# Attention scores computed twice: by queries for the maximum, by keys for the exponentials

## The diff under test

The scores are still computed with the queries on the partitions, but only for the maxima. The maxima go into a padded tile (`shifts`), which TensorE turns in two transposes; VectorE builds queries in which a row that the head doesn't use holds the shift (`qa`), GpSimd builds keys with -1 in that row (`ka`), and a second set of products with the keys on the partitions gives the shifted scores directly. The weights are clipped from below after the exponentials. The PSUM banks are dealt out anew: projections that lay in the four single banks move into the score banks. The loads at the start are reordered, the spreading of the two global scales over the partitions takes one product instead of a transpose and a product, the last batches are rearranged, and some small operations change their engine.

```diff
         TENANTS = {
-            "A": [("XT", 2, "act_xt", 1, 1), ("PV", -1, "dve_o", 1, 1)],
-            "B": [("T2", -1, "act_neg", 4, 3), ("Q", 1, "act_q", 1, 1), ("WO", -2, "dve_x1", 1, 1)],
-            "C": [("T3", -1, "act_neg", 4, 4), ("V", 0, "act_v", 1, 1), ("T0", 0, "act_neg", 4, 1)],
-            "D": [("K", 1, "act_km", 2, 2), ("T1", 0, "act_neg", 4, 2)],
+            "A": [("K", 1, "act_km", 2, 2), ("T0", 0, "act_neg", 4, 1)],
+            "B": [("Q", 1, "act_q", 1, 1), ("T1", 0, "act_neg", 4, 2)],
+            "C": [("T2", 0, "act_neg", 4, 3)],
+            "D": [("XT", 2, "act_xt", 1, 1), ("T3", 0, "act_neg", 4, 4)],
         }
+        BANK_M, BANK_WO, BANK_V, BANK_PV = [ps_s[:, k, :] for k in range(4)]
...
-        def spread_max(eng, earlier):
-            eng.wait_ge(s["dve_part"], earlier + 1)
-            eng.transpose(ps_o[0:1, 256:256 + P], small[:, 0:1], ident[:, :]).then_inc(s["pe_small"], 1)
-            eng.wait_ge(s["dve_part"], earlier + 2)
-            eng.matmul(ps_o[:, 384:385], ones[0:1, :], small[0:1, 1:2],
-                       start=True, stop=True).then_inc(s["pe_small"], 1)
+        def spread_max(eng, nth):
+            eng.wait_ge(s["dve_part"], nth)
+            eng.matmul(ps_o[:, 256:256 + P], ones[:, :], spread_diag[:, :], start=True, stop=True) \
+               .then_inc(s["pe_small"], 1)
...
             def scores(b):
...
-                wait(eng, s["dve_sub"], (b - 1).count(2, 2))
+                wait(eng, s["dve_qa"], (b - 1).count())
+                wait(eng, s["act_v"], (b - 1).count())
+                if (b - 3).there():
+                    wait(eng, s["dve_x1"], (b - 3).count())
+                if (b - 2).there():
+                    wait(eng, s["dve_o"], (b - 2).count())
...
-            def turn_scores(b, m, w, name, at):
-                if not m.there():
-                    return
-                tenant(b, name, at)
-                bank = {"B": BANK_B, "C": BANK_C, "D": BANK_D}[at]
-                wait(eng, s["dve_sub"], m.count(2, 1 + w // 2))
-                for j in range(4):
-                    mm = eng.transpose(bank[:, j * P:(j + 1) * P], sp[:, w, j * P:(j + 1) * P], ident[:, :])
-                mm.then_inc(s["pe_t"], 1)
+            def turn_shifts(b):
+                if not b.there():
+                    return
+                wait(eng, s["dve_m"], b.count())
+                for e in range(2):
+                    at = (P + 16) * e
+                    mm = eng.transpose(BANK_M[:, e * P:(e + 1) * P], shifts[:, at:at + P], ident[:, :])
+                mm.then_inc(s["pe_m"], 1)
+
+            def shifted_scores(b, banks):
+                if not b.there():
+                    return
+                wait(eng, s["pool_ka"], b.count())
+                wait(eng, s["dve_qa"], b.count())
+                if banks is STRIPS:
+                    for w, bank in enumerate("ABCD"):
+                        tenant(b, f"T{w}", bank)
+                for c in range(KC):
+                    for e in range(2):
+                        for w, bank in enumerate(banks):
+                            rows, j = slice(32 * w, 32 * w + 32), 2 * c + e
+                            mm = eng.matmul(bank[:, j * P:(j + 1) * P], ka[b.par][rows, c, e, :], qa[rows, c, e, :],
+                                            start=True, stop=True)
+                mm.then_inc(s["pe_st"], 1)
...
             def step(b):
                 scores(b)
-                turn_scores(b, b - 1, 2, "T2", "B")
-                turn_scores(b, b - 1, 3, "T3", "C")
                 project_keys(b)
...
                 project_queries(b)
...
+                turn_shifts(b)
                 project_values(b)
-                turn_rows(b)
                 project_out(b)
+                if b.i is not None or b.c != -1:
+                    turn_rows(b)
                 weigh(b)
-                turn_scores(b, b, 0, "T0", "C")
-                turn_scores(b, b, 1, "T1", "D")
+                shifted_scores(b, STRIPS)
...
+            def spare_keys(n):
+                wait(eng, s["act_km"], n.count(2, 2))
+                wait(eng, s["pe_st"], (n - 2).count())
+                row = spare_row[:, :, :].rearrange("p c (e o) -> p c e o", o=1).broadcast_to([P, KC, 2, S])
+                eng.tensor_tensor(ka[n.par][:, :, :, :], km[n.par][:, :, :, :], row, ALU.add).then_inc(s["pool_ka"], 1)
...
             def clamp_max(b):
                 if b.there():
                     wait(eng, s["dve_max"], b.count())
-                    eng.tensor_scalar(mc[:, :, :], mx[:, :, :], CLAMP, -CLAMP, ALU.min, ALU.max) \
-                       .then_inc(s["dve_m"], 1)
+                    wait(eng, s["pe_m"], (b - 1).count())
...
+                    to = shifts[:, 16:].rearrange("p (e w r) -> p w r e", e=2, w=4)[:, :, 0:KC, :]
+                    eng.tensor_scalar(to, mx[:, :, :].rearrange("p w (c e) -> p w c e", c=KC), CLAMP, LOW - CLAMP,
+                                      ALU.min, ALU.max).then_inc(s["dve_m"], 1)
 
-            def shift(b, half):
+            def shifted_rows(b):
                 if b.there():
-                    ws = slice(2 * half, 2 * half + 2)
-                    wait(eng, s["dve_m"], b.count())
-                    wait(eng, s["pe_t"], (b - 1).count(4, 2 * half + 2))
-                    m = mc[:, ws, :].rearrange("p w (j o) -> p (w j) o", o=1).broadcast_to([P, 8, P])
-                    eng.scalar_tensor_tensor(
-                        out=sp[:, ws, :].rearrange("p w (j t) -> p (w j) t", j=4),
-                        in0=ps_s[:, ws, :].rearrange("p w (j t) -> p (w j) t", j=4),
-                        scalar=-CLAMP, in1=m, op0=ALU.max, op1=ALU.subtract).then_inc(s["dve_sub"], 1)
+                    wait(eng, s["pe_m"], b.count())
+                    wait(eng, s["pe_st"], (b - 1).count())
...
+                    for e in range(2):
+                        shift = BANK_M[:, e * P:(e + 1) * P].rearrange("p (o t) -> p o t", o=1).broadcast_to([P, KC, P])
+                        rows = eng.scalar_tensor_tensor(out=qa[:, :, e, :], in0=qT[b.par][:, :, :],
+                                                        scalar=own_rows[:, e:e + 1], in1=shift,
+                                                        op0=ALU.mult, op1=ALU.add)
+                    rows.then_inc(s["dve_qa"], 1)
+
+            def clip(b, half, weights):
+                if b.there():
+                    wait(eng, s["act_exp"], b.count(2, half + 1))
+                    eng.tensor_scalar(weights, weights, FLOOR, None, ALU.max).then_inc(s["dve_clip"], 1)
+
+            def clips(b):
+                for half in range(2):
+                    clip(b, half, pT[:, 2 * half:2 * half + 2, :])
...
                 turn_back(b - 2)
-                shift(b, 0)
-                shift(b, 1)
+                clips(b - 1)
+                shifted_rows(b)
```

More of the change, by code:

```diff
@@ L10 @@
+import math
 from contextlib import ExitStack
@@ L31 @@
 CLAMP = 10000.0
+LOW = 60.0
+FLOOR = math.exp(-LOW)
 QMAX = 127.0
@@ L194, in xattn_ffn @@
             km = [sba(f"km{k}", [P, KC, 2, S]) for k in range(2)]
+            ka = [sba(f"ka{k}", [P, KC, 2, S]) for k in range(2)]
+            qa = sba("qa", [P, KC, 2, S])
+            shifts = sba("shifts", [P, 2 * P + 16])
             vaug = [sba(f"vaug{k}", [P, H, 32]) for k in range(2)]
             mx = sba("mx", [P, 4, 4])
-            mc = sba("mc", [P, 4, 4])
-            sp = sba("sp", [P, 4, 512])
             pT = sba("pT", [P, 4, 512])
@@ L287, in xattn_ffn @@
         ROUNDED = {9: 0, 15: 1, 27: 2}
+        STRIPS = [bank[:, :] for bank in ps_g]
+        LATE_STRIPS = [ps_s[:, w, :] for w in range(4)]
         GP = [(1, 3, 4)] * (NG - 1) + [(1, 3)]
@@ L361, in _ @@
             load_ctx(Ix(1))
-            load_x(Ix(2))
+            for b in (2, 3, 4):
+                load_x(Ix(b))
             gate_or_up_load(eng, w_gate, wg_f, "wg_in")
-            load_x(Ix(3))
+            load_x(Ix(5))
+            load_wo()
             gate_or_up_load(eng, w_up, wu_f, "wu_in")
-            load_wo()
-            load_x(Ix(4))
-            load_x(Ix(5))
             down_load(eng)
@@ L541, in step @@
                 scores(b)
-                turn_scores(b, b - 1, 2, "T2", "B")
-                turn_scores(b, b - 1, 3, "T3", "C")
                 project_keys(b)
+                if b.i is None and b.c == 0:
+                    turn_rows(b - 1)
                 project_queries(b)
+                if b.i is None and b.c == 0:
+                    keep_busy(BANK_C, ones[:, :], wq[:, :, :].rearrange("p k c -> p (k c)"), 1)
+                turn_shifts(b)
                 project_values(b)
-                if b.i is None and b.c == 0:
-                    keep_busy(BANK_A, ones[:, :], wq[:, :, :].rearrange("p k c -> p (k c)"), 1)
-                turn_rows(b)
                 project_out(b)
+                if b.i is not None or b.c != -1:
+                    turn_rows(b)
                 weigh(b)
```

(154 more changed lines are left out.)

251 lines of the change are left out of this document (114 added, 137 removed).

## What the kernel has to compute

```python
q = (layernorm(x) @ Wq + bq)      # split into 16 heads of 16
k = (ctx @ Wk + bk)
v = (ctx @ Wv + bv)
attn = clip(einsum('bhqd,bhkd->bhqk', q, k) * 0.25, -10000, 10000)
x = x + (softmax(attn) @ v) @ Wo + bo
z = layernorm(x)
xq = fake_quant(z)                       # scale from the largest |z| of all batches
h = fake_quant(silu(xq @ wq_gate.T) * (xq @ wq_up.T))   # scale from the largest |h| of all
out = x + h @ wq_down.T
```

## Where the time went without the edit

| what | value |
|---|---|
| median of three runs | 370.15 us (368.1 to 371.86) |
| the profiled execution, its time | 368.72 us |
| the profiled execution, its span | 366.7 us |
| mean granted TensorE clock | 0.998 |
| TensorE matmul busy | 345.5 us (94%) |
| VectorE busy | 332.4 us (91%) |
| ScalarE busy | 281.4 us (77%) |
| GpSimd busy | 197.0 us (54%) |

### Its profile

How to read it: one execution, slowest core, us unless ns; L and a number is a source line. 1 busy time by engine, 2 the same in 40 slices (tenths; PEclk the granted TensorE clock), 3 DMA queues, 4 the chain that set the end, 5 groups by cost and what they waited for, 6 DMA issues and landing times.

```text
span 366.7 us, 9820 instructions
## 1 busy us (share of the span) xinstructions
PE 345.5 (94%) x3415; PEld 256.2 (70%) x3415; DVE 332.4 (91%) x594; ACT 281.4 (77%) x530; POOL 197.0 (54%) x355
## 2 busy tenths in 40 slices
PE   6799999999999999999999999999888999977995
PEld 3678888878887887887888888888653434433552
DVE  2679999999999999999999999999985899987997
ACT  2578886898788877878867778876778999939980
POOL 4733566665566665556666565662331757721342
PEclk9999999999999999999999999999999999999999
DMA  7910001110001110001111000000000000000445
GB/s 219 273 61 29 28 27 37 39 30 25 27 27 34 37 36 27 27 28 27 26 37 39 25 11 14 13 20 5 1 3 0 2 0 2 0 1 3 144 143 172
DMA packets 19750, 15.57 MB, mean 42 GB/s; under 512 B 2426, under 2 KB 19452, under 8 KB 19708
## 3 DMA queue, kind: packets, MB, share of 16 engines
q1 hardware_dynamic: 18704, 14.16, 13.0%
q10 hardware_dynamic: 1004, 0.86, 0.8%
HBM read 10.82 MB, written 4.19 MB: 41 GB/s over the span
## 4 chain that ended last, share of the span: by engine, by line
DVE 36%; PE 35%; ACT 10%; issue 10%; DMA 4%; SPq 2%; POOL 1%; DVEq 1%; POOLq 0%; ACTq 0%
DVE mx L995 11%; PE ps_g L498 7%; DVE sp L1010 6%; PE ps_s L486 4%; PE ps_g L516 4%; PE ps_g L473 4%; PE ps_g L440 3%; DVE o L1062 3%; ACT Hb L847 3%; DMA X<-in_x 2%; PE ps_g L639 2%; DVE y L1347 2%; DVE X L1107 2%; DVE stats L1117 2%; PE ps_s L645 2%
## 5 line engine op out<-in xcount | busy, mean ns | idle before, releaser
L722 ACT ACTIVATE pT<-ps_g 128x512 f32<-128x512 f32 x124 | 67.3, 594 | 46.7 <-PE ps_g L498 46.6
L995 DVE TENSOR_REDUCE mx<-ps_s 128x16 f32<-128x2048 f32 x32 | 73.2, 2287 | 5.0 <-PE ps_s L486 3.3
L1010 DVE SCALAR_TENSOR_TENSOR sp<-ps_s,mc 128x1024 f32<-128x1024 f32 x64 | 74.2, 1198 | 0.1
L498 PE MATMUL ps_g<-consts_sb,sp 128*128 128x128 f32 x496 | 67.7, 279 | 0.7 <-ACT vaug L764 0.7
L728 ACT ACTIVATE pT<-pT 128x1024 f32<-128x1024 f32 x62 | 65.6, 1058 | 1.9
L498 PEld LDWEIGHTS ps_g<-consts_sb,sp 128*128 128x128 f32 x496 | 53.2, 141 | 17.0 <-issue 15.7
L908 POOL TENSOR_TENSOR vareps<-mv,eps_sb 128x1 f32<-128x1 f32 x32 | 6.1, 192 | 74.1 <-DVE mv L1087 74.1
L974 POOL TENSOR_TENSOR Hb<-Hb,upc 128x512 f32<-128x512 f32 x23 | 29.0, 1277 | 23.6 <-ACT upc L853 14.8
L486 PE MATMUL ps_s<-km,qT 32*128 32x256 f32 x512 | 36.7, 400 | 0.0
L473 PE MATMUL ps_g<-wo,attnT 128*128 128x256 f32 x124 | 33.1, 389 | 1.4 <-DVE attnT L1071 1.1
L516 PE MATMUL ps_g<-pT,vaug 128*32 128x128 f32 x992 | 33.7, 276 | 0.6 <-ACT xhT L759 0.6
(11 more groups left out here) (185 smaller groups left out, 753.0 us busy)
## 6 DMA issues: line engine op xcount, KB each, us to landing
X<-in_x SPq DMA_DIRECT2D x32, 128.0 KB, 2.3
out<-y SPq DMA_DIRECT2D x15, 256.0 KB, 2.4
ctx<-in_ctxT SPq DMA_DIRECT2D x32, 64.0 KB, 1.8
ctx<-in_ctxT SPq DMA_DIRECT2D x32, 32.0 KB, 2.0
wd_f<-in_w_down SPq DMA_DIRECT2D x1, 704.0 KB, 4.3
wg_f<-in_w_gate SPq DMA_DIRECT2D x1, 640.0 KB, 5.5
wu_f<-in_w_up SPq DMA_DIRECT2D x1, 640.0 KB, 6.1
wq<-in_Wq ACTq DMA_DIRECT2D x1, 256.0 KB, 4.4
```

What stands on the lines that cost most here:

```text
L498: mm = eng.transpose(bank[:, j * P:(j + 1) * P], sp[:, w, j * P:(j + 1) * P], ident[:, :])
L722: eng.activation(pT[:, w, :], bank[:, :], ACT.Relu, scale=-1.0).then_inc(s["act_neg"], 1)
L995: eng.tensor_reduce(mx[:, :, :], ps_s[:, :, :].rearrange("p w (j t) -> p w j t", j=4), AX.X, ALU.max).then_inc(s["dve_max"], 1)
L1010: eng.scalar_tensor_tensor(out=sp[:, ws, :].rearrange("p w (j t) -> p (w j) t", j=4), in0=ps_s[:, ws, :].rearrange("p w (j t) -> p (w j) t ...
```

## Measured

The edit cost 7.9% of the run time.

The changed kernel takes 399.2 us (median of four runs, 398.24 to 400.73) against 369.77 us before; the ratio on record is 1.0786, 95% interval 1.0747 to 1.0825. It is slower. The profiled execution spans 396.4 us against 366.7 us.

What follows compares the result with a forecast made beforehand. TensorE and VectorE were both taken as full; a new order of waits would add 8 to 20 us over some 31 batches, and the two ends give back 4 to 6, from 369.77 us to 377 us, range 363 to 390.

Steps and rivals of the forecast that it cites:

- The rival: In the no-clips experiment: the added VectorE passes lengthen the batch; 1.0 us or more per batch comes back, 358 to 372 us; no chance given.
- the order of waits: Batch loop: shifts and turns of two batches no longer overlap, so a batch goes from 8.03 to 8.3 to 8.7 us.
- its 8 to 20 us for all batches: Batch loop: the longer batches add 8 to 20 us over some 31 batches.
- one line: TensorE after the maximum: values, output projection, weighting, shifted scores and next scores run one after another.
- VectorE's work: Per batch: two shifted copies (2 x 1.196 us) go, two preparations and two clips come; 0.2 us less to 0.6 more.
- the sixteen added products: TensorE, each batch: sixteen more small products, put at 1.1 us.
- TensorE's work: Per batch: sixteen transposes (2 x 1.09 us) go, two transposes (0.3 us) and small products come; about 7.3 us.
- Its idle time: TensorE, each batch: 1.0 to 1.3 us idle, as only key and query projections can run beside the row maximum.
- the banks that are emptied last: Batch loop: the next scores need the PSUM banks that are emptied last, so they stand at the line's end.
- the shorter scale spreads, the earlier weight turns and the reordered loads: Start and end of the kernel: together they give back perhaps 4 to 6 us.

## Review

### Why the direction was right and the size was wrong

The forecast was 377 us, in a range of 363 to 390; the kernel took 399.2 us. The main cause of the slowdown is a wait and not work. In the changed kernel the next batch's scores start only when two lines of work, both released by the row maximum, have ended: one on TensorE (turn of the shifts, values, output projection, weighting, shifted scores) and one on VectorE (clips, row preparation, residual, statistics, turn of the heads). VectorE then waits about 0.8 us per batch for those scores. This made a batch 8.64 us long instead of 7.96 on average, 19.5 us of the 29.7 us lost in the profiled runs. With the value projection moved ahead of the wait and the heads turned earlier, and not one operation fewer, the kernel took 381.5 us instead of 399.2, and its quiet batches, those with little weight work, took 7.81 to 7.83 us, where before the change such a batch took 7.76 to 7.79 and in the changed kernel 8.40. The rival, that VectorE's added clips lengthen the batch, fell for the changed kernel as it stands: without the clips VectorE had 9.1 us less to do in 78 us, the median batch stayed at 8.40 us, and the kernel took 393.5 us.

Point by point:

- The prediction said that a batch would grow to 8.3 to 8.7 us because the order of waits changes. It measured 8.64 us on average (median 8.40), and its 8 to 20 us for all batches held, at the upper end, with 19.5. That one line gave the right length was partly luck: the second line, which the forecast did not work out, happens to be about as long.
- It said that VectorE's work would change by -0.2 to +0.6 us per batch and that TensorE's would fall. So it was: clips and preparations measured 2.41 us where 2.39 us went, and the sixteen added products took 1.17 us against an estimate of 1.1 (their row counts 32, two for each). TensorE's work was put at about 7.3 us and measured 7.62 us in the batch from 206.50 to 215.21 us. Its idle time was put at 1.0 to 1.3 us; the rows show 0.89 us before the shifts and 0.20 us before the scores.
- It saw one line where there are two. It laid the loop to TensorE's order alone, and named the banks that are emptied last only in passing. Taking the values out of TensorE's line alone moved the median batch from 8.40 to 8.34 us; turning the heads early alone gained nothing (8.37 us in quiet batches, 403.4 us in all), because the heads then waited 0.67 us in a quiet batch for the weighting, which stands behind the values on TensorE. The two lines end within 0.2 us of each other and meet at the weighting, so each edit alone left the other line in the way.
- The step that failed is the sentence that the shorter scale spreads, the earlier weight turns and the reordered loads "give back perhaps 4 to 6 us at the two ends". The two ends cost 10.2 us instead: 5.9 us at the start and 4.3 us at the end. That is some 15 us of the 22 us between the forecast of 377 us and the 399.2 us measured; most of the rest is that the batches came out at the upper end of their range.
- At the start the first maximum did come earlier, at 10.93 us instead of 12.57. But three loads of x in a row held the queue until 9.04 us, the context of the third batch landed behind the weights, and its keys waited 6.0 us. With only the old order of loads the kernel took 393.5 us, 5.7 us less than 399.2; in its profile the third maximum came 3.0 us earlier, at 29.87 us. The other 2.9 of the 5.9 us stayed, and the keys still waited 1.88 us; what causes that rest was not tried.
- At the end the clock is the visible difference. Where the feed-forward block begins, the granted clock was 0.62 from 306 to 313 us, against 1.00 from 277 to 284 us in the kernel before. The clock had already fallen once before that, to 0.57 from 287.4 to 291.4 us. The five variants in which this first fall is missing (values early, heads early, both, both with the old loads, no clips) took 109.7 to 110.7 us for the end; the changed kernel and the one with only its loads put back have both falls and took 113.0 us; the kernel before has neither and took 108.7 us. This points to the clock for the larger part of the 4.3 us, but no run changed the clock or the end by itself, so the division stays open. The shorter scale spreads and the earlier weight turns were not tried singly.

These are the two windows, first of the kernel after:

```profile
306.00:313.00 7.00, 6.39 (x31) 3.18 (x30) 2.51 (x7) 4.89 (x7) 1.16 (x1) 0.62 0.00 0
```

and of the kernel before:

```profile
277.00:284.00 7.00, 5.98 (x36) 2.87 (x36) 4.10 (x9) 5.85 (x10) 1.63 (x2) 1.00 0.00 0
```

With both edits and the old order of loads the kernel took 377.4 us, still 2.0% above the kernel before (1.0197, interval 1.0146 to 1.0248). Its profile spans 9.4 us more: 2.7 us lie at the start, 29 x 0.20 = 5.7 us in the batches, chiefly those in which weights or small constants are prepared (8.6 to 9.6 us), and 1.0 us at the end. What lengthens those batches was not tried, but the windows point to VectorE's own work. A quiet batch and a long one of this kernel:

```profile
54.82:62.63 7.81, 7.74 (x110) 6.20 (x110) 7.49 (x17) 5.83 (x14) 6.83 (x12) 1.00 0.11 31
37.55:46.99 9.44, 9.30 (x124) 7.83 (x124) 9.13 (x20) 7.47 (x16) 7.38 (x12) 1.00 0.09 29
```

and the same two of the kernel before:

```profile
50.72:58.51 7.79, 7.79 (x91) 6.53 (x90) 7.67 (x16) 6.02 (x13) 5.00 (x11) 1.00 0.11 32
34.87:42.96 8.09, 8.09 (x94) 6.83 (x93) 7.89 (x17) 6.37 (x14) 4.99 (x10) 1.00 0.11 32
```

(The third busy time is VectorE's.) From the quiet batch to the long one VectorE's busy time grows by 1.64 us and the batch by 1.63; before, these were 0.22 and 0.30 us. With the waits gone both engines are nearly full again, TensorE 7.74 and VectorE 7.49 of 7.81 us, so work that the waits had hidden can show.

### What to carry to other kernels

When results move into the buffers that the next round's first operation writes, list all that must be read out before that operation can start: every such read joins the loop, and the round lasts as long as the slowest of the lines that lead to it. Where two lines end together, an edit on one can show next to nothing (0.06 us a batch here) and both together much more; try them together before giving either up. Forecast the ends of a kernel by the same rows as its middle: a gain there that is only hoped for belongs in the range and not in the sum.

### What the runs showed of the hardware that was not expected

A wait of TensorE can be followed by slower products, and so cost more than its length. In the changed kernel, a wait of 2.09 us before the shifts was followed by a stretch at the lower of the two clock levels (1.2 instead of 2.4 GHz), with a granted clock of 0.83 over the 10.1 us from 179.0 to 189.1 us. Rows of that batch, from the timeline of the kernel after:

```profile
181.60 0.69 PE L523 MATMUL ps_s<-consts_sb,shifts 128*128 128x128 f32 x2 [2.09 <-DVE shifts L1047]
182.08 1.06 PE L470 MATMUL ps_s<-wv,ctx 128*128 128x256 f32 x2
...
183.79 1.65 PE L493 MATMUL ps_s<-wo,attnT 128*128 128x256 f32 x4
```

The value products took 1.06 us instead of 0.60 and the output projection 1.65 instead of 1.03, and the batch 10.04 us. The many waits of 0.89 us left the clock at 1.00. But the length of a wait alone does not decide. With the heads turned early, waits of 2.25, 2.26 and 2.39 us were followed by the lower clock, and waits of 2.17 (twice) and 2.44 us were not. The first of these, with values at full speed behind it:

```profile
81.88 0.44 PE L523 MATMUL ps_s<-consts_sb,shifts 128*128 128x128 f32 x2 [2.17 <-DVE shifts L1047]
82.16 0.60 PE L470 MATMUL ps_s<-wv,ctx 128*128 128x256 f32 x2
```

The Trainium skill, "TensorE: Matmul & The Clock Gate", Part 1, says that the array's default is the lower clock and that activity releases it; the trace agrees, in that the lower clock came after waits, if not after all of them.

The clips slowed GpSimd. GpSimd's subtraction `Z<-X,mv` of 256 elements took 612 ns before the change, 1069 ns after it, and 613 ns again with the clips left out; its one-element addition `vareps` went from 189 to 642 and back to 189 ns. Rows of GpSimd from 182 to 260 us, kernel after:

```profile
L960 POOL TENSOR_TENSOR Z<-X,mv 128x256 f32 x6 | 6.4, 1069 | 0.0
...
L957 POOL TENSOR_TENSOR vareps<-mv,eps_sb 128x1 f32<-128x1 f32 x9 | 5.8, 642 | 0.0
```

and with the clips left out:

```profile
L960 POOL TENSOR_TENSOR Z<-X,mv 128x256 f32 x6 | 3.7, 613 | 0.0
...
L957 POOL TENSOR_TENSOR vareps<-mv,eps_sb 128x1 f32<-128x1 f32 x10 | 1.9, 189 | 0.0
```

The Trainium skill, "SBUF — State Buffer", section "Who interferes with whom", says that a VectorE `tensor_scalar` in a mode that uses two ports and a GpSimd instruction shut each other out for a whole instruction, whichever starts first. The trace agrees: the two GpSimd instructions that fall beside the clips are longer by about 0.45 us each, and the profile counts that as busy time. It cost no time in the changed kernel, where the median batch was 8.40 us with the clips and without them. Whether GpSimd held up the clips in turn is not shown: single clips took 0.678 to 1.060 us.
